# Start of a gated cross-attention and memory layer on one core: first entry's tokens normalised and turned around the plan, head 0 and 1's loads and splits in another order

## The chip, the cores and the metric

One Trainium2 chip, one of its cores. The time is the device time of one execution of the whole program in microseconds; lower is better.

## What is computed

A batch of two entries of 512 tokens of width 1024 attends to 1024 context rows of its own entry with 32 heads of 128, and a small memory layer with a router follows. The mask lets every row of entry b see the context keys from a length of that entry on, the same keys for all its rows. The change lies in the attention's start; the memory layer is `_L0_ffn_ref` of the reference, and is left out here.

```python
def _L0_xattn_ref(hidden_q, hidden_kv, attention_mask, position_bias, Wq, Wk, Wv, Wo):
    q = (hidden_q @ Wq).reshape(b, lq, h, dh)
    k = (hidden_kv @ Wk).reshape(b, lk, h, dh)
    v = (hidden_kv @ Wv).reshape(b, lk, h, dh)
    score = jnp.einsum('bqhd,bkhd->bhqk', q, k) * scale + position_bias
    score = jnp.where(mask, score, neg_inf)
    probs = jax.nn.softmax(score, axis=-1)
    ctx = jnp.einsum('bhqk,bkhd->bqhd', probs, v).reshape(b, lq, h * dh)
    return ctx @ Wo
...
x = x + jnp.tanh(g_xattn[0]) * _L0_xattn_ref(_layernorm(x), ctx_4096, mask_BxSxS2_bk0, fside, Wq, Wk, Wv, Wo)
x = x + jnp.tanh(g_ffn[0]) * _L0_ffn_ref(_layernorm(x), ...)
```

## The kernel before, in words

PE is TensorE, DVE VectorE, ACT ScalarE, POOL GpSimd; SP issues the DMAs, all on one queue and in the order in which they are written. Each engine runs its own hand-written list of instructions and waits on semaphores that the others raise.

**Plan.** The program has three bodies, chosen on the device. DVE reduces the whole mask (`mask_all`, 1 MB) to 32 grains of keys for each entry (L1797, `seen`), PE sums them over partitions (L2643), and 16 small DVE steps (L1800 to L1817) find where each entry's visible keys begin and which body fits. Each engine then waits for `plan_step`, reads the mode and branches. The profiled execution takes the tight body: 160 keys an entry from a window start, 320 columns for both entries together (`TC`).

**Precision.** Every fp32 operand of a large product is held as a high part (a copy by ACT, L2673, rounded to fp32r) and a low part (source less high part, by DVE, L1031 or L1032). A product is three passes: high by high, high by low, low by high. A projection is 8 chunks of the width by three passes, 24 products: `kq` part 0 is K (320 columns, L1858), parts 1 and 2 are Q of the first and second entry (512 columns, L2207), and `v_mms` is V (L1858 into `turn_ps`).

**Start of the tight body.** Tokens are normalised (statistics L1042 and L1043, `make_rstd` L1045, then `normal` on DVE, L1058) two tiles at a time into `xn_stage`; `start_group` on PE turns four 128x128 blocks of half a tile into a PSUM bank (L1844); ACT and DVE split the bank into `xnT_p` or `ctxT_n`. Groups 0 to 7 are the first entry, 8 to 13 the context (10 and 11 of 64 rows), 14 to 21 the second entry, and PE waits for the split of group k - 4 before it turns group k. Then come K and Q of the first entry after group 13, and Q of the second after group 21. In DVE's list Wk, Wq, Wv of head 0 and the second entry's statistics stand between (L1485 to L1515).

**Heads.** `head(g)` (PE L2273, DVE L1442, ACT L2985): scores of eight query tiles with three of V's products behind each; K of head g+1; V and the probabilities turned; first half of Q of head g+1; probabilities by V; second half of Q. On DVE each tile has `add_low` (L1401) and `score` (L1395), on ACT an exponential (L2949), then `share_p` (L1407 to L1414) and ACT's copy of V (`vT_all`). POOL adds the masking to the bias tiles (L945). Head 0 also splits Wk and Wq of head 1. Thirty-two heads follow one another, then Wo in three sweeps and the memory layer.

## Time and profile before

| | us |
|---|---|
| median of 3 runs (lowest, highest) | 1280.07 (1279.67, 1284.48) |
| the profiled execution | 1280.75 |
| its span, first to last instruction | 1278.9 |
| PE busy / DVE / ACT / POOL in the span | 1215.6 / 825.2 / 586.4 / 187.6 |
| mean granted TensorE clock, share of full | 0.981 |

In the profile times are from the first instruction. A timeline row merges instructions of one line that stand close together; the number after it in brackets is the engine's idle time before it and what ended that. L2673 and L1031 are lines of helpers that every split uses, so they are told apart by their tiles. The ends of PE's products are modelled. `x8` on turning rows are eight blocks, two groups.

### The profile page before, as it was taken

What the parts mean: (1) busy time and instruction counts of PE and PEld (TensorE: products, weight loads), DVE (VectorE), ACT (ScalarE), POOL (GpSimd) and SP (SyncE); (2) the same over time, 40 slices, a digit from 0 to 9 for tenths busy, and PEclk for the clock granted to TensorE, in tenths of its full rate; (3) what the DMA queues carried; (4) which work ended last, traced back from release to release, by engine and by line L of the source; (5) the groups of instructions that cost most, each with busy time, mean ns of one, the idle gap of its engine ahead of it and who ended that gap; (6) DMA issues with size and microseconds to landing.
All of it is one profiled execution on the core that took longest, in us unless ns stands there. A gap on an engine that the chain in (4) does not pass through costs nothing.

```text
span 1278.9 us, 19525 instructions
## 1 busy us (share of the span) xinstructions
PE 1215.6 (95%) x6463; PEld 1058.0 (83%) x6463; DVE 825.2 (65%) x1873; ACT 586.4 (46%) x1220; POOL 187.6 (15%) x283
## 2 busy tenths in 40 slices
PE   2799999999999999999999999799999999999986
PEld 2689889899899898898898898688888787788864
DVE  6777777777777777777777777522222664565465
ACT  2355555555555555555555555521111333453533
POOL 0112112112112112121121121000000051011022
PEclk9799999999999999999999999899999999999988
DMA  8244454454454453553553545665555576576613
GB/s 260 70 130 131 120 170 123 126 170 117 139 161 113 150 155 109 157 149 109 166 141 108 173 134 175 177 253 189 192 192 196 197 268 213 189 237 221 239 66 134
DMA packets 195761, 208.45 MB, mean 163 GB/s; under 512 B 14594, under 2 KB 146692, under 8 KB 195524
## 3 DMA queue, kind: packets, MB, share of 16 engines
q1 hardware_dynamic: 195652, 207.12, 51.5%
q8 instruction: 53, 0.87, 0.3%
q14 instruction: 56, 0.46, 0.1%
HBM read 169.33 MB, written 37.75 MB: 162 GB/s over the span
## 4 chain that ended last, share of the span: by engine, by line
PE 90%; DVE 5%; ACT 2%; DMA 1%; issue 1%; DVEq 0%; SPq 0%; ACTq 0%
PE proj_ps L2207 27%; PE turn_ps L2350 10%; PE score_ps L2350 10%; PE turn_ps L1858 9%; PE proj_ps L1858 8%; PE proj_ps L2350 3%; PE turn_ps L1844 3%; PE score_ps L1844 3%; PE proj_ps L2392 2%; PE head_ps L2269 2%; PE out_ps L2269 2%; PE out_ps L2350 2%; PE head_ps L2350 2%; PE score_ps L2243 1%; PE proj_ps L2328 1%
## 5 line engine op out<-in xcount | busy, mean ns | idle before, releaser
L1031 DVE TENSOR_TENSOR wo_n<-wo_in,wo_n 128x1024 fp32r<-128x1024 f32 x96 | 126.6, 1320 | 219.6 <-ACT wo_n L2673 219.4
L945 POOL TENSOR_TENSOR bias_n<-bias_n,hide_n 128x160 f32<-128x160 f32 x256 | 136.9, 559 | 653.0 <-DMA bias_n<-in_fside_Bx32xSxS_dram 601.0
L2673 ACT ACTIVATE wo_n<-wo_in 128x1024 fp32r<-128x1024 f32 x96 | 101.7, 1059 | 255.5 <-PE out_ps L2350 139.6
L2207 PE MATMUL proj_ps<-xnT_p,wq 128*128 128x512 f32 x768 | 182.5, 393 | 1.4 <-DVE xnT_p L1031 1.4
L2207 PE MATMUL proj_ps<-xnT_p,wq_odd 128*128 128x512 f32 x768 | 181.3, 392 | 0.3 <-DVE wq_odd L1031 0.3
L2207 PEld LDWEIGHTS proj_ps<-xnT_p,wq 128*128 128x128 f32 x768 | 143.9, 189 | 31.3 <-DVE xnT_p L1031 1.8
L2207 PEld LDWEIGHTS proj_ps<-xnT_p,wq_odd 128*128 128x128 f32 x768 | 143.0, 188 | 29.9 <-DVE wq_odd L1031 0.6
L1858 PE MATMUL turn_ps<-ctxT_n,wv 128*128 128x320 f32 x768 | 163.8, 322 | 0.0
L2949 ACT ACTIVATE probs_n<-probs_n,row 128x160 f32<-128x160 f32 x256 | 109.5, 428 | 111.3 <-DVE row L1395 108.1
L2350 PE MATMUL turn_ps<-wo_n,oT_in 128*128 128x512 f32 x576 | 149.0, 394 | 0.0
L2350 PE MATMUL score_ps<-wo_n,oT_in 128*128 128x512 f32 x576 | 146.3, 390 | 0.0
L2673 ACT ACTIVATE qT_p<-proj_ps 128x512 fp32r<-128x512 f32 x64 | 38.3, 598 | 197.5 <-PE proj_ps L2207 197.5
L2350 PEld LDWEIGHTS score_ps<-wo_n,oT_in 128*128 128x128 f32 x576 | 108.1, 188 | 22.9
L2350 PEld LDWEIGHTS turn_ps<-wo_n,oT_in 128*128 128x128 f32 x576 | 106.3, 188 | 22.6 <-issue 1.3
L1858 PE MATMUL proj_ps<-ctxT_n,wk 128*128 128x320 f32 x768 | 119.5, 312 | 1.4 <-DVE ctxT_n L1031 1.4
L1858 PEld LDWEIGHTS proj_ps<-ctxT_n,wk 128*128 128x128 f32 x768 | 115.4, 190 | 1.6 <-DVE ctxT_n L1031 1.6
L1858 PEld LDWEIGHTS turn_ps<-ctxT_n,wv 128*128 128x128 f32 x768 | 114.2, 189 | 0.0
L1401 DVE TENSOR_TENSOR bias_n<-score_ps,bias_n 128x160 f32<-128x160 f32 x128 | 41.2, 322 | 71.6 <-PE score_ps L2244 63.3
L966 POOL TENSOR_SCALAR hs_n<-hs_n,scal 128x1024 f32<-128x1024 f32 x8 | 23.2, 2906 | 413.2 <-PE proj_ps L2328 413.2
L1032 DVE SCALAR_TENSOR_TENSOR qT_p<-proj_ps,qT_p 128x512 fp32r<-128x512 f32 x64 | 44.3, 692 | 52.9 <-ACT qT_p L2673 50.1
L1031 DVE TENSOR_TENSOR pT_n<-turn_ps,pT_n 64x512 fp32r<-64x512 f32 (+1 forms) x96 | 65.9, 686 | 1.5
L2673 ACT ACTIVATE pT_n<-turn_ps 64x512 fp32r<-64x512 f32 (+1 forms) x96 | 53.5, 591 | 1.2 <-PE turn_ps L1844 0.7
(252 smaller groups left out, 1863.1 us busy)
## 6 DMA issues: line engine op xcount, KB each, us to landing
wo_in<-in_L_xattn_Wo_dram SPq DMA_DIRECT2D x96, 512.0 KB, 4.0
oT_dram<-oT_n SPq DMA_DIRECT2D x64, 512.0 KB, 3.9
bias_n<-in_fside_Bx32xSxS_dram SPq DMA_DIRECT2D x256, 80.0 KB, 2.1
raw<-in_L_xattn_Wk_dram SPq DMA_DIRECT2D x32, 512.0 KB, 5.1
raw<-in_L_xattn_Wq_dram SPq DMA_DIRECT2D x32, 512.0 KB, 5.6
raw_v<-in_L_xattn_Wv_dram SPq DMA_DIRECT2D x32, 512.0 KB, 4.0
oT_in<-oT_dram SPq DMA_DIRECT2D x32, 512.0 KB, 4.0
oT_in<-oT_dram SPq DMA_DIRECT2D x64, 256.0 KB, 2.7
```

The lines of the kernel that those rows point to most:

```text
L945: nc.gpsimd.tensor_tensor(bias_n[:, n, :], bias_n[:, n, :], hide_n[:, n, :], ALU.add).then_inc(bias_masked, 1)
L1031: return V.tensor_tensor(dst, src, hi.bitcast(F32), ALU.subtract)
L1032: return V.scalar_tensor_tensor(out=dst, in0=src, scalar=scale, in1=hi.bitcast(F32), op0=ALU.mult, op1=ALU.subtract)
L1401: V.tensor_tensor(bias_n[:, t, :], SCORE_BANKS[t % 4][:, KW:2 * KW], bias_n[:, t, :], ALU.add).then_inc(low_added, 1)
L1844: last = pe.transpose(dst[:, n * P:n * P + rows], blk, ident[0:rows, 0:rows])
L1858: return pe.matmul(dst[:, 0:cols.stop - cols.start], w[m][:, a, c * DH:(c + 1) * DH], src[:, b, c, cols], start=(n == 0), stop=(n == 3 * N ...
L2207: return pe.matmul(dst[:, 0:cols.stop - cols.start], weights[:, a, c * DH:(c + 1) * DH], src[:, b, c, cols], start=(n == 0), stop=(n == 3 ...
L2269: mm = pe.matmul(PV_BANKS[n // 2][:, :], v_n[:, a, 3 * (n // 2), :], pT_n[:, n, h, :], start=(n == 0 and (a, h) == PASSES[0]), stop=(n == ...
L2350: mm = pe.matmul(ACC_ALL[j][:, :], oT_in[:, k % 4, t // 2, a, t % 2 * P:(t % 2 + 1) * P], wo[k % 3][:, b, n * BANK:(n + 1) * BANK], start= ...
L2392: mm = pe.matmul(N_UNITS[u][:, 0:cols.stop - cols.start], wuT[:, a, c, u * P:(u + 1) * P], hT[:, b, c, cols], start=(c == 0 and n == 0), s ...
L2673: return A.activation(dst, src, ACT.Copy, scale=scale)
L2949: A.activation(probs_tile(t), probs_tile(t), ACT.Exp, bias=negmax_p[:, t:t + 1], scale=-1.0, accum_out=rowsum_p[:, t:t + 1]).then_inc(exp_ ...
```

## The change

- SP: x of the first entry is loaded ahead of `mask_all`; Wq, Wk and y of the second entry follow it, ahead of the wait for the plan. After the plan: context, the two masks, Wv, the eight bias tiles of head 0 (without their wait for group 13), then Wk, Wq and Wv of head 1. `mask_all` and the context's staging lie in other memory.
- Ahead of the branch: DVE makes the first entry's statistics and reciprocals before the plan, with one more step that gives -mean/std; ACT normalises with it (Identity with scale and bias); PE turns groups 0 and 1 before the sum of `seen` and 2 to 7 after it; DVE splits groups 0 to 7, Wq and Wk after the plan and before it reads the mode.
- Tight body: PE runs context groups 8 to 11, half of Q of the first entry, groups 12 and 13, the rest of Q, K, all of V, scores of tiles 0 and 1, groups 14 to 21 (in four other PSUM banks), scores 2 and 3, Q of the second entry. DVE takes the mask and the second entry's statistics between the splits; ACT normalises two of the second entry's tiles and DVE two, in place in `y`.
- Head 0 has only score tiles 4 to 7 left, and no V products; the splits of Wk and Wq of head 1 stand ahead of Q's second half.
- The other two bodies are edited to match, and this input doesn't run them.

The diff, cut to what the tight body runs (lines of context cut too):

```diff
@@ -155,7 +155,7 @@
     mask_in = at("mask_in", PT, [P, QT, SK], U8)
-    mask_all = at("mask_all", PT, [P, B, QT, SK], U8)
+    mask_all = at("mask_all", (KQ_K[0] + 4 * KB, 8 * KB), [P, B, QT, SK], U8)
     ctxT_p = at("ctxT_p", part(C, 0, 32), [P, 2, NC, B * QUARTER], F32R)
@@ -171,6 +171,7 @@
     xn_stage = at("xn_stage", PT, [P, 2, D])
+    stage_n = [at("stage_n", part(C, 24, 8), [P, 2, D]), stage_p[1]]
     hs1_paired = at("hs1_paired", part(X, 0, 16), [P, QT, D])
...
@@ -368,7 +375,8 @@
         norm_step = sem("norm_step")
-        STATS_STEPS, RSTD_STEPS = 3 * QT, 6
+        STATS_STEPS, RSTD_STEPS = 3 * QT, 7
+        LEAD = 2 * QT
         std_done = sem("std_done")
...
@@ -761,22 +771,19 @@
                 def load_ctx(tile, first, rows, b, key):
-                    sp.dma_start(stage_p[tile // 2][first:first + rows, tile % 2, :],
+                    sp.dma_start(stage_n[tile // 2][first:first + rows, tile % 2, :],
                                  ctx_rows[bass.ds(window_key[b] + (b * SK + key), rows), :]).then_inc(ctx_load[tile], DMA)
...
                 load_ctx(2, 0, P, 1, TAIL)
-                load_y(1)
-                load_weight_n("q", 0)
-                load_weight_n("v", 0)
                 for b in range(B):
                     sp.dma_start(mask_n[:, b * QT:(b + 1) * QT, :], mask_t[b][:, :, bass.ds(window_key[b], KW)]).then_inc(mask_load, DMA)
-                load_weight_n("k", 1)
-                when(start_lo, 14)
+                load_weight_n("v", 0)
                 for t in range(T):
                     load_bias(0, t)
+                load_weight_n("k", 1)
                 load_weight_n("q", 1)
...
@@ -893,9 +898,11 @@
             scalar_in(G_X, g_xattn, g_in)
+            load_x(0)
             sp.dma_start(mask_all[:, :, :, :], mask.rearrange("b (t p) k -> p b t k", p=P)).then_inc(mask_all_load, DMA)
+            load_weight("q", 0)
             load_weight("k", 0)
-            load_x(0)
+            load_y(1)
             sp.wait_ge(plan_step, PLANNED)
...
@@ -1052,6 +1059,9 @@
                 did(V.tensor_tensor(s(RSTD), s(R0), s(V3), ALU.mult))
+                if shift:
+                    did(V.scalar_tensor_tensor(out=s(V1), in0=moments[:, half * QT:half * QT + QT, 0], scalar=-1.0, in1=s(RSTD),
+                                               op0=ALU.mult, op1=ALU.mult), wait=False)
             def normalise(dst, src, half, t):
@@ -1061,6 +1071,11 @@
                 tile_stats(norm, probs, t, 0)
+
+            def lead_group(k):
+                dve.wait_ge(start_hi, k + 1)
+                dst = start_dst_n(k)
+                less(dst[:, LO], start_src_n(k), dst[:, HI]).then_inc(start_lo, 1)
             def head_out(g):
...
@@ -1365,26 +1377,16 @@
             def attend_tight():
-                count[0], norms[0] = INIT_STEPS, 0
-
-                def kq(g, part_):
-                    dve.wait_ge(kq_hi, 3 * g + part_ + 1)
+                count[0], norms[0] = INIT_STEPS, STATS_STEPS + RSTD_STEPS
+
+                def kq(g, part_, nth=None):
+                    dve.wait_ge(kq_hi, 3 * g + (part_ if nth is None else nth) + 1)
                     if part_ == 0:
...
                     ins.then_inc(kq_lo, 1)
-
-                def start_group(k):
-                    dve.wait_ge(start_hi, k + 1)
-                    dst = start_dst_n(k)
-                    less(dst[:, LO], start_src_n(k), dst[:, HI]).then_inc(start_lo, 1)
-
-                def normal(t):
-                    if t >= 2:
-                        dve.wait_ge(start_ps, 2 * (t - 1) + (6 if t >= QT + 2 else 0))
-                    normalise(xn_stage[:, t % 2, :], (y0, y)[t // QT][:, t % QT, :], t // QT, t % QT).then_inc(xn_done, 1)
                 def score(g, t):
@@ -1440,20 +1442,16 @@
                 def head(g, first, last):
-                    add_low(g, 0)
-                    for t in range(T):
+                    add_low(g, QT if first else 0)
+                    for t in range(QT if first else 0, T):
                         if t + 1 < T:
...
                         score(g, t)
-                        if first and t == 1:
-                            weight_n("k", 1)
                         if t == 5:
...
                     share_p(g, 1)
-                    if first:
-                        weight_n("q", 1)
                     def fill(n):
@@ -1482,37 +1480,33 @@
                         split_wo(2)
-                for t in range(QT):
-                    dve.wait_ge(x_load[t], DMA)
-                    tile_stats(norm, y0, t, 0)
-                weight_n("k", 0)
-                make_rstd(norm, 0, std_done, 1)
-                normal(0)
-                normal(1)
-                for t in range(QT):
-                    start_group(2 * t)
-                    start_group(2 * t + 1)
-                    if t + 2 < QT:
-                        normal(t + 2)
-                for k in range(8, 14):
-                    start_group(k)
-                weight_n("q", 0)
-                weight_n("v", 0)
-                kq(0, 0)
-                dve.wait_ge(y_load, DMA)
-                for t in range(QT):
-                    tile_stats(norm, y, t, 1)
-                make_rstd(norm, 1, std_done, 2)
-                kq(0, 1)
-                normal(QT)
-                normal(QT + 1)
+                for k in range(8, 12):
+                    lead_group(k)
                 dve.wait_ge(mask_load, DMA * B)
                 V.tensor_scalar(hide_n[:, :, :], mask_n[:, :, :], 0.0, MASKED, ALU.is_equal, ALU.mult).then_inc(hide_done, 1)
+                dve.wait_ge(y_load, DMA)
+                tile_stats(norm, y, 0, 1)
+                tile_stats(norm, y, 1, 1)
+                lead_group(12)
+                lead_group(13)
+                weight_n("v", 0)
+                tile_stats(norm, y, 2, 1)
+                kq(0, 1, 0)
+                tile_stats(norm, y, 3, 1)
+                make_rstd(norm, 1, std_done, 2, True)
+                kq(0, 0, 1)
+                for t in (2, 3):
+                    normalise(y[:, t, :], y[:, t, :], 1, t).then_inc(xn_again, 1)
+                for k in range(14, 22):
+                    lead_group(k)
+                add_low(0, 0)
                 for t in range(QT):
-                    start_group(14 + 2 * t)
-                    start_group(15 + 2 * t)
-                    if t + 2 < QT:
-                        normal(QT + t + 2)
+                    if t + 1 < QT:
+                        add_low(0, t + 1)
+                    score(0, t)
+                weight_n("k", 1)
+                weight_n("q", 1)
+                kq(0, 2)
                 run_tight(head)
...
@@ -1819,7 +1800,14 @@
             assert count[0] == INIT_STEPS
+            for t in range(QT):
+                x_stats(0, t)
+            make_rstd(norm, 0, std_done, 1, True)
             make_plan()
+            for k in range(LEAD):
+                lead_group(k)
+            weight("q", 0)
+            weight("k", 0)
             dve.wait_ge(gate_done, 1)
@@ -1857,6 +1845,21 @@
                                  start=(n == 0), stop=(n == 3 * NC - 1))
+
+            def lead_group(k):
+                if k >= 4:
+                    pe.wait_ge(start_lo, k - 3)
+                if 8 <= k < 14:
+                    j = (k - 8) // 2
+                    pe.wait_ge(ctx_load[j], DMA * (2 if j == 1 else 1))
+                    src = stage_n[j // 2][0:2 * TAIL if j == 1 else P, j % 2, :]
+                else:
+                    t = k // 2 if k < 8 else QT + (k - 14) // 2
+                    pe.wait_ge(*((xn_done, t + 1) if t < QT + 2 else (xn_again, t - QT - 1)))
+                    src = xn_stage[:, t % 2, :] if t < QT else y[:, t - QT, :]
+                c = 4 * (k % 2)
+                turn_blocks(start_bank_n(k), [src[:, (c + n) * P:(c + n + 1) * P] for n in range(4)],
+                            2 * TAIL if k in (10, 11) else P).then_inc(start_ps, 1)
             def out_group(g, i):
...
@@ -2215,26 +2220,11 @@
                         mm.then_inc(v_ps, 1)
-                def start_group(k):
-                    if k >= 4:
-                        pe.wait_ge(start_lo, k - 3)
-                    if 8 <= k < 14:
-                        j = (k - 8) // 2
-                        pe.wait_ge(ctx_load[j], DMA * (2 if j == 1 else 1))
-                        src = stage_p[j // 2][0:2 * TAIL if j == 1 else P, j % 2, :]
-                    else:
-                        t = k // 2 if k < 8 else QT + (k - 14) // 2
-                        pe.wait_ge(xn_done, t + 1)
-                        src = xn_stage[:, t % 2, :]
-                    c = 4 * (k % 2)
-                    turn_blocks(START_PAIRED[k % 4], [src[:, (c + n) * P:(c + n + 1) * P] for n in range(4)],
-                                2 * TAIL if k in (10, 11) else P).then_inc(start_ps, 1)
-
                 def scores(g, t, first):
...
                     if t == 0 and first:
-                        pe.wait_ge(start_lo, 22)
+                        pe.wait_ge(start_lo, 14)
                     if t >= 4:
@@ -2271,9 +2261,10 @@
                 def head(g, first, last):
-                    for t in range(T):
+                    for t in range(QT if first else 0, T):
                         scores(g, t, first)
-                        v_mms(g, range(3 * t, 3 * t + 3))
+                        if not first:
+                            v_mms(g, range(3 * t, 3 * t + 3))
                     def fill(n):
@@ -2292,16 +2283,28 @@
                     fill(2)
-                for k in range(14):
-                    start_group(k)
+                for k in range(8, 12):
+                    lead_group(k)
+                pe.wait_ge(start_lo, 8)
+                for n in range(3 * NC, 9 * NC // 2):
+                    kq(0, n, (None, None, None))
+                lead_group(12)
+                lead_group(13)
+                for n in range(9 * NC // 2, 6 * NC):
+                    kq(0, n, (None, None, None))
                 pe.wait_ge(start_lo, 14)
-                for n in range(6 * NC):
+                for n in range(3 * NC):
                     kq(0, n, (None, None, None))
+                v_mms(0, range(3 * NC))
+                scores(0, 0, True)
+                scores(0, 1, True)
                 for k in range(14, 22):
-                    start_group(k)
+                    lead_group(k)
                 pe.wait_ge(start_lo, 22)
+                scores(0, 2, True)
+                scores(0, 3, True)
                 for n in range(6 * NC, 9 * NC):
-                    kq(0, n, (None, None, (kq_lo, 1)))
+                    kq(0, n, (None, None, (kq_lo, 2)))
                 run_tight(head)
...
@@ -2639,9 +2642,13 @@
             pe.wait_ge(dve_step, INIT_STEPS)
+            pe.wait_ge(ident_done, 2)
+            lead_group(0)
+            lead_group(1)
             pe.wait_ge(seen_done, B)
             pe.matmul(out_ps[:, 0:B * NG], ones[:, :], seen[:, :, :].rearrange("p b n -> p (b n)"), start=True, stop=True).then_inc(seen_ps, 1)
-            pe.wait_ge(ident_done, 2)
+            for k in range(2, LEAD):
+                lead_group(k)
             pe.wait_ge(plan_step, PLANNED)
@@ -2671,6 +2678,21 @@
                 return A.activation(dst, src, ACT.Copy, scale=scale)
+
+            def std_of(b, n):
+                act.wait_ge(norm_step, n)
+                A.activation(token[:, STD, b * QT:(b + 1) * QT], var_of(b), ACT.Sqrt, bias=scal[:, EPS_C:EPS_C + 1]).then_inc(std_done, 1)
+
+            def normal(t):
+                act.wait_ge(norm_step, (t // QT + 1) * (STATS_STEPS + RSTD_STEPS))
+                if 2 <= t < QT:
+                    act.wait_ge(start_ps, 2 * (t - 1))
+                A.activation(xn_stage[:, t % 2, :] if t < QT else y[:, t - QT, :], (y0, y)[t // QT][:, t % QT, :], ACT.Identity,
+                             bias=token[:, V1, t:t + 1], scale=token[:, RSTD, t:t + 1]).then_inc(xn_done, 1)
+
+            def lead_group(k):
+                act.wait_ge(start_ps, k + 1)
+                copy(start_dst_n(k)[:, HI], start_src_n(k)).then_inc(start_hi, 1)
             def weight(m, g, free):
...
@@ -2923,18 +2943,14 @@
                 count[0] = 0
-                def kq(g, part_):
-                    act.wait_ge(kq_ps, 3 * g + part_ + 1)
+                def kq(g, part_, nth=None):
+                    act.wait_ge(kq_ps, 3 * g + (part_ if nth is None else nth) + 1)
                     act.wait_ge(score_done, T * g)
...
                     ins.then_inc(kq_hi, 1)
-
-                def start_group(k):
-                    act.wait_ge(start_ps, k + 1)
-                    copy(start_dst_n(k)[:, HI], start_src_n(k)).then_inc(start_hi, 1)
                 def out_n(g, b):
@@ -2984,13 +3000,9 @@
                     kq(g, 2)
-                    for t in range(T):
+                    for t in range(QT if first else 0, T):
                         exp(g, t)
-                        if first and t == 0:
-                            weight_n("k", 1)
                     vT_all(g)
-                    if first:
-                        weight_n("q", 1)
                     def fill(n):
@@ -3019,21 +3031,20 @@
                         split_wo(2)
-                def std_of(b):
-                    act.wait_ge(norm_step, STATS_STEPS + b * (STATS_STEPS + RSTD_STEPS))
-                    A.activation(token[:, STD, b * QT:(b + 1) * QT], var_of(b), ACT.Sqrt, bias=scal[:, EPS_C:EPS_C + 1]).then_inc(std_done, 1)
-
-                weight_n("k", 0)
-                std_of(0)
-                for k in range(14):
-                    start_group(k)
-                weight_n("q", 0)
+                for k in range(8, 14):
+                    lead_group(k)
                 weight_n("v", 0)
-                kq(0, 0)
-                std_of(1)
-                kq(0, 1)
+                kq(0, 1, 0)
+                kq(0, 0, 1)
+                std_of(1, 2 * STATS_STEPS + RSTD_STEPS)
+                normal(QT)
+                normal(QT + 1)
                 for k in range(14, 22):
-                    start_group(k)
+                    lead_group(k)
+                weight_n("k", 1)
+                for t in range(QT):
+                    exp(0, t)
+                weight_n("q", 1)
                 run_tight(head)
...
@@ -3313,6 +3317,16 @@
                 run_paired(act, head)
+            std_of(0, STATS_STEPS)
+            normal(0)
+            normal(1)
+            for t in range(QT):
+                lead_group(2 * t)
+                lead_group(2 * t + 1)
+                if t < 2:
+                    normal(t + 2)
+            weight("q", 0, (kq_ps, 0))
+            weight("k", 0, (kq_ps, 0))
             act.wait_ge(plan_step, PLANNED)
```

## Rows read from the trace of the kernel before

**Rows 1.** The page: busy tenths of PE in 40 slices.
```profile
PE   2799999999999999999999999799999999999986
```

**Rows 2.** Chain of waits, 84 to 170 us: start us, us, what.
```profile
93.63 0.14 PE score_ps L2243
...
117.22 0.15 PE score_ps L2243
```

**Rows 3.** Timeline to 24 us: start, length, engine, line, op, out<-in, count.
```profile
1.19 0.42 SPq L896 DMA_DIRECT2D mask_all<-in_mask_BxSxS_bk_dram  x1
...
7.32 2.34 DVE L1797 TENSOR_REDUCE seen<-mask_all 128x32 f32<-128x1024 int32 x2 [6.29 <-DMA mask_all<-in_mask_BxSxS_bk_dram]
...
9.81 0.66 PE L2643 MATMUL out_ps<-seen,ones 128*128 128x64 f32 x2 [9.81 <-DVE seen L1797]
...
13.79 0.16 DVE L1817 TENSOR_TENSOR plan<-found 128x1 int32<-128x1 f32 x1
...
14.82 1.06 ACT L2673 ACTIVATE wk<-raw 128x1024 fp32r<-128x1024 f32 x1 [11.18 <-DVE plan L1817]
...
14.98 1.29 DVE L1042 BATCH_NORM_STATS2 stats<-probs 128x6 f32<-128x512 f32 x2 [1.03 <-issue]
...
15.89 1.28 ACT L3024 ACT_TABLE_LOAD   x1
...
16.17 1.96 SPq L764 DMA_DIRECT2D stage_p<-in_ctx_dram  x4
...
20.48 0.21 DVE L1043 BATCH_NORM_AGGREGATE moments<-stats 128x2 f32<-128x12 f32 x1
...
21.86 0.16 DVE L1048 TENSOR_SCALAR token<-moments 128x4 f32<-128x4 f32 x1
...
23.07 1.53 DVE L1058 TENSOR_SCALAR xn_stage<-probs,moments,token 128x1024 f32<-128x1024 f32 x2
```

**Rows 4.** Timeline, 23 to 78 us, as above.
```profile
23.93 1.97 PE L1844 MATMUL score_ps<-ident,xn_stage 128*128 128x128 f32 x8 [13.46 <-DVE xn_stage L1058]
...
30.05 1.06 PE L1844 MATMUL turn_ps<-ident,xn_stage 128*128 128x128 f32 x8 [0.33 <-DVE xn_stage L1058]
...
31.34 1.29 DVE L1031 TENSOR_TENSOR xnT_p<-turn_ps,xnT_p 128x512 fp32r<-128x512 f32 x2 [0.17 <-ACT xnT_p L2673]
...
35.95 5.32 PE L1858 MATMUL proj_ps<-ctxT_n,wk 128*128 128x320 f32 x24 [1.41 <-DVE ctxT_n L1031]
...
37.29 1.22 DVE L1031 TENSOR_TENSOR wv<-raw_v,wv 128x1024 fp32r<-128x1024 f32 x1
...
41.11 5.63 PE L2207 MATMUL proj_ps<-xnT_p,wq 128*128 128x512 f32 x24
...
50.89 1.94 PE L1844 MATMUL turn_ps<-ident,xn_stage 128*128 128x128 f32 x8 [4.15 <-DVE xn_stage L1058]
...
60.52 7.07 PE L2207 MATMUL proj_ps<-xnT_p,wq 128*128 128x512 f32 x24 [1.41 <-DVE xnT_p L1031]
...
72.80 0.41 PE L2243 MATMUL turn_ps<-kT_n,qT_p 128*128 128x320 f32 x1 [1.01 <-DVE row L1395]
...
76.87 0.63 ACT L2673 ACTIVATE vT<-turn_ps 128x256 f32<-128x256 f32 x2
```

**Rows 5.** DMA issues, 0 to 90 us: count, KB each, median us to landing.
```profile
y<-in_x_dram SPq DMA_DIRECT2D x1, 2048.0 KB, 11.2
...
stage_p<-in_ctx_dram SPq DMA_DIRECT2D x2, 512.0 KB, 4.9
```

**Rows 6.** Windows: length, busy PE, PEld, DVE, ACT, POOL, clock, DMA, GB/s.
```profile
12.00:14.00 2.00, 0.00 (x0) 0.00 (x0) 1.64 (x10) 0.00 (x0) 0.00 (x0) 1.00 0.57 227
...
24.00:26.00 2.00, 2.00 (x10) 2.00 (x11) 0.88 (x2) 0.66 (x2) 0.00 (x0) 1.00 1.02 412
...
36.00:38.00 2.00, 2.00 (x8) 2.00 (x9) 1.85 (x2) 1.06 (x2) 0.00 (x0) 0.51 0.24 61
...
50.00:52.00 2.00, 1.11 (x6) 1.15 (x7) 2.00 (x4) 0.00 (x0) 0.00 (x0) 0.50 0.00 0
```

77 lines of the change are left out of this document (29 added, 48 removed).

## The prediction

> **What bounds the kernel now.** I read the page first: of the 40 slices PE is short of seven tenths only in the first, and nearly all others stand at nine [rows 1]. Then the chain of waits in order of time: head 1's first score product starts at 93.63 us and head 2's at 117.22, so a head takes 23.59 us, and in the chain between them only PE stands [rows 2]. From head 1 on PE sets the pace, and the change leaves each later head as it is. So the question is only when head 1 starts.
>
> The timeline of that stretch shows where. The mask lands 6.0 us after its issue, the plan is finished at 13.95, and only then do the first entry's statistics begin, though x, mask and Wk have left the queue by 14 us [rows 3, 6]. PE gets its first tokens at 23.93, then turns 14 groups at the pace of DVE, projects K and half of Q, and waits again until 50.85 while DVE makes the second entry's statistics. Eight groups follow, 50.89 to 60.5, then Q's other half, which ends at 67.59 [rows 4]. Call that end E. Head 0 then takes 93.63 - 67.59 = 26.0 us to head 1's first score.
>
> **The change, step by step.** I make a new timetable from the durations of these rows; all times are us of the profiled span.
>
> 1. *Loads.* x (2 MB) goes ahead of the mask (1 MB). Mask, Wk and x are 3.67 MB, and the last of them move in 12 to 14 us [rows 6]; x and mask are 3.15 MB, so the mask lands near 12 rather than at 7.2. x's tiles land from about 5 to 9. Wq, Wk and all of y (2 MB) stand behind the mask and in front of the plan's wait on SP: 6.3 MB at the 0.3 to 0.4 TB/s of the busy windows [rows 6] are through by about 21.
> 2. *Statistics before the plan.* Four tiles take 14.98 to 20.69, 1.4 us each, and the steps from variance to reciprocal 1.2 us plus one more of 0.2 for the shift [rows 3]. Begun at 5 and held by the last tile of x, they end at 12.5. ACT then writes the tokens (1.05 us a tile, by its 128x1024 copy) instead of DVE, which loses four normalisations of 0.8 us and two of y's [rows 3].
> 3. *The plan.* The reductions take 2.34 us from 12.5. PE turns two groups first: tokens at 13.6, 8 blocks 1.97, so the sum of `seen` starts at 15.6 instead of 14.9 and the plan takes 4.14 us more as before (9.81 to 13.95): done at 19.8, 5.8 us later than before [rows 3, 4].
> 4. *Rest of the first entry.* DVE's eight low halves wait behind the plan: 8 x 0.64 = 5.1, held a little by PE's 0.24 us a block: 25.3. Two weight splits at 1.23 give 27.9, the reading of the mode 1.03 (13.95 to 14.98): 28.9 [rows 3, 4]. The context is issued 2.2 us after the plan as now, at 22.0, and needs 4.9 us [rows 3, 5]: it lands by 27.6 and is hidden.
> 5. *DVE after that.* Context groups 0-3 (2 x 0.64 + 2 x 0.37) 2.0; mask 0.8; two tiles' statistics 2.8; two groups 1.3; Wv 1.2; a tile 1.4; Q's low half 0.7; a tile 1.4; reciprocals 1.5; K's low half 0.5. Sum 13.6, from the durations of the same instructions in the timeline [rows 3, 4] (those of 0.4 to 0.8 us are 2.7 of it): 42.5. *PE in the same time:* Q's first half from 29.3 (5.6 warm to 7.1 part cold) with two groups inside (1.0), K 3.7, V as much: 43.3 to 45 [rows 4]. The two run level. Take 44.0, and 44.5 after the score products of tiles 0 and 1 (0.23 each).
> 6. *The second entry's groups.* ACT's two tokens are done at 43.4 and 44.4, DVE's two beside them. The eight groups took 9.6 us (50.89 to 60.52), with DVE's other two normalisations among them [rows 4]. Now DVE's pace alone gives 0.5 + 0.6 + 8 x 0.68 = 6.5, and PE's at the lower clock 8 x 0.96 + 1.3 = 9.0: done between 51.0 and 53.5. I take 52.0, as PE works without a long gap from 29 on, unlike before.
> 7. *Q's other half.* Scores 2 and 3, 0.45, then 5.6 to 7.1; with 6.3, E = 58.8, against 67.59.
> 8. *Head 0.* The 26.0 are 2.4 above a later head's 23.59: waits on the bias (1.0 in one row, [rows 4]) and on head 1's splits, which stood in head 0 and now run under Q's half (2.1 on ACT, 2.5 on DVE). I leave 0.5 of them. V's 24 products (3.8 here) and four score pairs (0.9) have gone: 23.6 - 4.7 = 18.9. Waits that come: the scores of tile 4 have nothing in front of them, so PE stands through the split of Q on ACT and DVE (0.6 + 0.7 and hand-over, 1.4); and K of head 1 (3.5) is shorter than the chain of scores and exponentials up to V's copy, which ended at 77.5, 10 us after Q's half [rows 4], and by my count 6.8 us after it now: 0.9. So 18.9 + 0.5 + 2.3 = 21.7, and head 1 starts at 80.5.
>
> The gain is 93.6 - 80.5 = 13.1. The profiled execution took 1280.75 (span 1278.9 plus 1.85 around it), 0.7 over the median of the runs, 1280.07. 1280.75 - 13.1 = 1267.6, and 1267.0 from the median; I say 1267.3. Covers: the bias loads move behind Wv and are wanted only at 51, and POOL's eight additions (4 us) lie there too; if that cover were gone, those 4 us. Head 1's Wk and Wq are loaded 15 us before they are split. A table load on ACT (1.28, [rows 3]) may appear at the square root of the second entry, since the first is now ahead of the branch: 0 to 1.3 us; I take none, since DVE's chain is as late as ACT's there.
>
> No row shows Identity. If it needed a table of its own it would cost the 1.28 us of [rows 3] in step 2, which step 3 would pass on whole; I take none, the nearest row being V's copy right behind Exp, which started with no load and no idle time [rows 4].
> The Trainium skill ("ScalarE: Activation LUTs", section on table sets) says that cheap functions such as identity and copy stand in every set. The trace agrees for the copy [rows 4]; for Identity no run shows it yet.
>
> **The rivals.**
 (The record says 1.00 in 24 to 26, though a block took 0.24 us there against 0.12 at 30.05, so it was low then too.) In the new order gaps come at 18 to 20, 24 to 26 and between groups. K, V and both halves fully cold would cost 96 products at twice the time, near 16 us over warm, but DVE's chain covers part of it, and 2.3 are already in. One more half and the groups cold (1.5 + 1.5 + 2) gives a gain of 8: 1272.
> The Trainium skill ("TensorE: Matmul & The Clock Gate", section on HAM oscillation) describes the same: gaps amid bursts bring the half rate back, each burst starting slow. The trace agrees in the low clock behind the gap that ended at 50.9 [rows 6].
> *B, the loads share the engines instead of following one another.* y's 2 MB took 11.2 us from issue [rows 5], long enough at the rates of [rows 6] for twice that, so what was issued behind it moved with it. Against it: the mask, issued first, landed 6.0 us later with 2.5 MB of Wk and x right behind it [rows 3]. If the mask were to land with Wq, Wk and y at about 20, everything after it shifts by 8: 1275.6.
> *C, better than forecast.* Everything warm and the groups at DVE's pace: E = 51.0 + 0.45 + 5.6 = 57.0 and a plan 2 us earlier because x lands sooner: gain 17, 1263.5.
> *D, slower.* The low clock lasts from the groups through head 0: its 18 us of K, Q, turns and sums become some 34, and with A's loss the gain of 13 is used up and about 8 lost: 1288. It decides once more than 13 us are added by cold products. Against it: PE brought the clock back within each long run of products: K's 24 took 5.32 us from a 0.51 start, Q's next 24 were at full rate [rows 4].
> *E, the gain is not there,* since DVE's chain simply moves: the plan comes 5.8 us later, and if DVE were late by as much again in front of the second entry's reciprocals (splits and statistics held by y or Wv), 13.1 - 9 = 4: 1276.
>
> **How the numbers follow.** Forecast (1264.5 to 1270.5) 0.60; C 0.12; A 0.14; B and E 0.10; D 0.04. For 8 in 10 the range takes C and A in and reaches toward B: 1262 to 1275. 0.5% is 6.4 us, about what a measurement of this kernel can tell from no change: faster means below 1273.7, which holds the forecast, C and A: 0.87; within 0.09; slower 0.04.
>
> **What would show it.** Right: the mask's reduction near 12.5, the plan near 20, turned tokens before it, Q's first half near 29, K and V ended near 44, the last group split by 52, Q's end near 59, head 1's first score near 80.5, and then 23.6 us a head as before. Wrong: `seen` late (B), 512-column products at 0.43 us in both halves (A), DVE idle on y or Wv before 42 (E), a gap ahead of head 0's turned V much over 1 us.

## The result and the profile after

| | before | changed |
|---|---|---|
| median of the first comparison (lowest, highest), 4 runs each | 1282.07 (1279.67, 1284.48) | 1267.81 (1263.91, 1269.89) |
| the profiled execution | 1280.75 | 1269.89 |
| its span | 1278.9 | 1268.1 |
| second comparison, 9 and 4 runs | 1281.54 | 1268.32 |

The ratio is 0.9887, 95% interval 0.9867 to 0.9907; the second comparison gives 0.9905 (0.989 to 0.992). The medians lie 14.3 and 13.2 us apart. Forecast were 1267.3 us and a gain of 13.1.

The page of the changed kernel, PE in 40 slices, to be held against [rows 1]:

```profile
PE   3899999999999999999999999799999999999985
```

The chain of waits in order of time, as in [rows 2]: head 1's first score product starts at 80.11 us instead of 93.63, and head 2's follows 23.58 us later, as before.

```profile
80.11 0.15 PE score_ps L2233
...
103.69 0.15 PE score_ps L2233
```

The timeline of the start (start, length, engine, line, operation, output and input, count, idle time before and what ended it) answers to [rows 3] and [rows 4]:

```profile
5.32 1.29 DVE L1049 BATCH_NORM_STATS2 stats<-probs 128x6 f32<-128x512 f32 x2 [4.29 <-DMA probs<-in_x_dram]
...
13.01 2.34 DVE L1778 TENSOR_REDUCE seen<-mask_all 128x32 f32<-128x1024 int32 x2
...
13.13 2.37 ACT L2690 ACTIVATE xn_stage<-probs,token 128x1024 f32<-128x1024 f32 x2 [1.30 <-DVE token L1063]
...
14.51 1.94 PE L1832 MATMUL score_ps<-ident,xn_stage 128*128 128x128 f32 x8 [14.51 <-ACT xn_stage L2690]
...
20.10 0.16 DVE L1798 TENSOR_TENSOR plan<-found 128x1 int32<-128x1 f32 x1
...
21.04 1.71 PE L1832 MATMUL score_ps<-ident,xn_stage 128*128 128x128 f32 x8 [2.73 <-DVE xnT_p L1038]
...
26.07 1.23 DVE L1038 TENSOR_TENSOR wq<-raw,wq 128x1024 fp32r<-128x1024 f32 x1 [0.25 <-ACT wq L2680]
...
27.46 1.21 PE L1832 MATMUL score_ps<-ident,stage_n 128*128 128x128 f32 x8 [3.00 <-DMA stage_n<-in_ctx_dram]
...
29.64 5.49 PE L2212 MATMUL proj_ps<-xnT_p,wq 128*128 128x512 f32 x12
...
35.80 2.98 PE L2212 MATMUL proj_ps<-xnT_p,wq 128*128 128x512 f32 x12
...
36.27 1.29 DVE L1038 TENSOR_TENSOR ctxT_n<-score_ps,ctxT_n 128x512 fp32r<-128x512 f32 x2 [2.00 <-ACT ctxT_n L2680]
...
38.61 3.68 PE L1846 MATMUL proj_ps<-ctxT_n,wk 128*128 128x320 f32 x24
...
44.14 0.48 DVE L1038 TENSOR_TENSOR kT_n<-proj_ps,kT_n 128x320 fp32r<-128x320 f32 x1
...
45.65 0.31 PE L2233 MATMUL score_ps<-kT_n,qT_p 128*128 128x320 f32 x1
...
46.13 0.60 PE L1832 MATMUL proj_ps<-ident,y 128*128 128x128 f32 x4
...
51.59 0.68 DVE L1038 TENSOR_TENSOR xnT_p<-out_ps,xnT_p 128x512 fp32r<-128x512 f32 x1
...
52.33 0.42 PE L2233 MATMUL turn_ps<-kT_n,qT_p 128*128 128x320 f32 x1 [1.74 <-DVE xnT_p L1038]
...
52.91 5.67 PE L2212 MATMUL proj_ps<-xnT_p,wq 128*128 128x512 f32 x24
```

and in a narrower window:

```profile
59.99 0.41 PE L2233 MATMUL score_ps<-kT_n,qT_p 128*128 128x320 f32 x1 [1.41 <-DVE qT_p L1039]
...
65.22 0.66 PE L1832 MATMUL score_ps<-ident,vT 128*128 128x128 f32 x4 [0.42 <-ACT vT L2680]
```

What to see, in order. The statistics run from 5.3 us, when the first tile of x has landed, and the mask is reduced at 13.01, when DVE has done with the reciprocals. PE turns from 14.51, ahead of the plan (20.26). It then stands 2.73 us until DVE comes back from the plan to the first split, and 3.00 for the context. The first 12 products of Q take 5.49 us, the next 12 take 2.98. DVE waits 2.00 for groups 12 and 13. K's low half is written at 44.14 to 44.62, the eight groups run from 46.13 to DVE's last split at 52.27, Q's second half ends at 58.59, and PE waits 1.41 for its split and 0.42 for V's copy.

The windows (length, busy us of PE, PEld, DVE, ACT, POOL, granted clock, DMA share, GB/s), against [rows 6]:

```profile
22.00:24.00 2.00, 2.00 (x11) 2.00 (x10) 1.96 (x4) 1.44 (x3) 0.00 (x0) 0.50 0.32 45
...
28.00:30.00 2.00, 2.00 (x14) 1.57 (x13) 1.68 (x4) 1.81 (x4) 0.00 (x0) 0.56 1.17 265
...
30.00:32.00 2.00, 2.00 (x6) 1.52 (x6) 2.00 (x6) 0.13 (x1) 0.00 (x0) 0.50 1.12 273
...
46.00:48.00 2.00, 2.00 (x19) 1.80 (x17) 0.68 (x2) 1.87 (x4) 0.00 (x0) 1.00 0.00 0
...
54.00:56.00 2.00, 2.00 (x11) 1.64 (x10) 1.39 (x3) 2.00 (x8) 0.49 (x1) 1.00 0.35 90
```

The clock is 0.50 at 22 to 24, behind PE's wait, 0.50 to 0.56 in 28 to 34 (1.2 instead of 2.4 GHz), and 1.00 from 36 us on through the second entry's groups and Q. What the record shows ahead of its first fall has to be held against the products: it has 1.00 at 14 to 16 too, but the eight blocks at 14.51 took 1.94 us, as the eight at 22.55 did (1.92) with 0.50 granted. So below the length of the products decides, and the granted clock stands beside it.

### The profile page after: what moved, and what is told of

It is laid out like the page before. It is cut to its first block, busy times and chain, and to the rows that moved or that the text cites. A ratio compares the mean times of both kernels' runs of the same rounds, so it can differ in the third digit from the quotient of the medians.

```text
span 1268.1 us, 19528 instructions
## 1 busy us (share of the span) xinstructions
PE 1214.5 (96%) x6463; PEld 1055.2 (83%) x6463; DVE 822.2 (65%) x1869; ACT 593.4 (47%) x1226; POOL 185.9 (15%) x283
## 4 chain that ended last, share of the span: by engine, by line
PE 90%; DVE 2%; DMA 1%; ACT 1%; issue 1%; SPq 0%; DVEq 0%; ACTq 0%
PE proj_ps L2212 27%; PE turn_ps L2353 10%; PE score_ps L2353 10%; PE turn_ps L1846 9%; PE proj_ps L1846 7%; PE proj_ps L2353 3%; PE score_ps L1832 2%; PE turn_ps L1832 2%; PE proj_ps L2395 2%; PE head_ps L2259 2%; PE out_ps L2259 2%; PE out_ps L2353 2%; PE head_ps L2353 2%; PE score_ps L2233 1%; PE proj_ps L2331 1%; PE head_ps L2385 1%
## 5 line engine op out<-in xcount | busy, mean ns | idle before, releaser
L2212 PEld LDWEIGHTS proj_ps<-xnT_p,wq_odd 128*128 128x128 f32 x768 | 143.0, 188 | 29.3
```

The lines of the kernel that those rows point to most:

```text
L2212: return pe.matmul(dst[:, 0:cols.stop - cols.start], weights[:, a, c * DH:(c + 1) * DH], src[:, b, c, cols], start=(n == 0), stop=(n == 3 ...
```

## The experiments

Unless it says otherwise, each is one edit of the changed kernel. The mark by which they are read is the start of K of head 2: the first of 24 products on the third head's K, 99.06 us in the kernel before and 85.54 in the changed one. It is less disturbed than the whole time, because what follows it is the same work in all of them. It still scatters: a second profile of the changed kernel (below) has it at 84.51. So differences at the mark are given against both, and where a small one matters a shorter stretch inside the start is compared.

```profile
99.06 3.69 PE L1858 MATMUL proj_ps<-ctxT_n,wk 128*128 128x320 f32 x24
```

```profile
85.54 3.69 PE L1846 MATMUL proj_ps<-ctxT_n,wk 128*128 128x320 f32 x24
```

**The mask ahead of x.**

```diff
+            sp.dma_start(mask_all[:, :, :, :], ...).then_inc(mask_all_load, DMA)
             load_x(0)
-            sp.dma_start(mask_all[:, :, :, :], ...).then_inc(mask_all_load, DMA)
```

> The changed kernel with the mask loaded ahead of x again; Wq, Wk and y stay behind both. Measure: the start of head 1's first score product, 80.11 us in the changed kernel. My theory (all before the branch is one DVE chain held by the last tile of x): the mask lands at 7 to 8 us, the last x tile near 12 instead of 9.5, DVE's order puts the statistics ahead of the mask, so the reduction of the mask starts near 15.3 instead of 13.01, the plan ends near 22.6, and head 1 starts 2.3 us later, at 82.4. Rival (the plan waits for the mask, so an early mask gives an early plan): plan before 20.3 and head 1 at or before 80.1. Rival (slack behind the plan takes it up): plan late, head 1 within 0.7 us of 80.1.

```profile
8.56 1.29 DVE L1049 BATCH_NORM_STATS2 stats<-probs 128x6 f32<-128x512 f32 x2 [7.53 <-DMA probs<-in_x_dram]
...
15.79 2.34 DVE L1778 TENSOR_REDUCE seen<-mask_all 128x32 f32<-128x1024 int32 x2
```

```profile
88.19 3.68 PE L1846 MATMUL proj_ps<-ctxT_n,wk 128*128 128x320 f32 x24
```

The mask's reduction starts 2.8 us later, the plan ends at 23.0, the mark is 2.65 us later than in the first profile and 3.7 than in the second; 2.3 was forecast. Both rivals fall: the mask lies there from 7.2 us on and DVE doesn't come to it. Of the first theory one half holds, that all before the branch is one chain of DVE. The other half doesn't: the last tile of x holds nothing. DVE waits for the first tile (until 8.56 here, until 5.32 in the changed kernel) and from then on its own statistics set the pace; for a later tile it waited 0.33 us in all in the changed kernel and not at all here. The whole time of the single execution was 1271.47.

**The plan first.** The lead is undone, the later order stays.

```diff
-            load_x(0)
             sp.dma_start(mask_all ...)
+            load_x(0)
...
+            make_plan()
             for t in range(QT):
                 x_stats(0, t)
             make_rstd(norm, 0, std_done, 1, True)
-            make_plan()
```

PE's sum of `seen` also stands ahead of groups 0 and 1.

> The changed kernel with the part 'first entry's tokens turned while the plan is made' undone: mask loaded ahead of x, DVE makes the plan first and then the first entry's statistics, PE sums before it turns. All later reorderings stay. Mark: K of head 2, 85.54 us. My theory: plan at 14.0, statistics 14 to 19.7, reciprocals to 21.2, tokens at 22.4, PE and DVE through the eight groups at 30.5, Wq and Wk at 33, against 28.44 in the changed kernel; the context waits ready, so the mark comes 4.5 to 5.2 us later, at 90.4. Rival (a plan 6 us earlier frees the context and the weights, and the chain recovers half): mark at 87.5 to 88.5. Rival (the lead gives all of the gain): mark at 97 or later.

```profile
32.38 1.22 DVE L1038 TENSOR_TENSOR wk<-raw,wk 128x1024 fp32r<-128x1024 f32 x1
```

```profile
32.60 2.98 PE L2212 MATMUL proj_ps<-xnT_p,wq 128*128 128x512 f32 x12 [0.78 <-DVE wq L1038]
```

```profile
88.87 3.68 PE L1846 MATMUL proj_ps<-ctxT_n,wk 128*128 128x320 f32 x24
```

The mark is 3.3 us later (4.4 against the second profile), less than the forecast 4.5 to 5.2. DVE's chain was as late as forecast: Wk's low half was done at 33.60 instead of 28.44, 5.2 us. But PE's first 12 products of Q took 2.98 us, not 5.49, so it was PE that waited (1.00 us, ahead of K) and not DVE, and the last group was only 1.86 us late (2.8 against the second profile); then the clock fell to 0.50 from 56 us and Q's second half ended another 1.6 later. The lead is thus worth 5.2 us of DVE's chain, of which the clock hid a part in this execution. The rival by which the early plan frees something comes near in number (it said 87.5 to 88.5), but what was won back was PE's clock, not an earlier context or weight; the third rival, that the lead is all of the gain, falls.

**y behind the plan.**

```diff
             load_weight("k", 0)
-            load_y(1)
...
+                load_y(1)
                 load_weight_n("v", 0)
```

> The changed kernel with the load of the second entry's tokens put back behind the plan, after the context and the masks. Mark: K of head 2, 85.54 us. My theory: y is issued near 25.5 and lands near 36.8 (11.2 us from issue in the kernel before), DVE's statistics of it start there instead of at 31.36, 2.0 us of that is taken by DVE's wait at 36.27, so the mark comes 3.3 us later, at 88.9; Wv, behind y, lands a little late but is not last. Rival (y shared the queue with x and the mask and so held up the plan; without it the plan is earlier): plan by 19.3, mark at 85.5 or earlier.

```profile
87.55 3.69 PE L1848 MATMUL proj_ps<-ctxT_n,wk 128*128 128x320 f32 x24
```

The mark is 2.0 us later (3.0 against the second profile); 3.3 was forecast. The plan ends at 20.04, between the 20.26 and 19.88 of the changed kernel's two profiles: y behind the mask does not hold up the mask, so the rival falls. DVE waited 4.15 us for y and began its statistics at 36.13, and PE waited 1.72 us for the last context group ahead of K. The mechanism holds; the size was a little too large.

**The sum of `seen` first.**

```diff
+            pe.wait_ge(seen_done, B)
+            pe.matmul(out_ps[:, 0:B * NG], ones[:, :], seen..., start=True, stop=True).then_inc(seen_ps, 1)
             lead_group(0)
             lead_group(1)
-            pe.wait_ge(seen_done, B)
-            pe.matmul(out_ps[:, 0:B * NG], ones[:, :], seen..., start=True, stop=True).then_inc(seen_ps, 1)
```

> The changed kernel with PE's sum of the mask's grains ahead of groups 0 and 1 instead of behind them. Mark: the start of K of head 2, 85.54 us in the changed kernel. My theory: PE stood in the way of the plan (the reduction ended at 15.35, PE turned until 16.25), so the plan ends 0.6 to 0.9 us earlier, at 19.3, and the DVE chain with it: mark at 84.8. Rival (the context, which PE waited for until 27.46, or PE's own turning takes it back): plan earlier but the mark within 0.3 us of 85.5.

```profile
84.32 3.69 PE L1846 MATMUL proj_ps<-ctxT_n,wk 128*128 128x320 f32 x24
```

From the start of the mask's reduction to the end of the plan it is 6.63 us (12.74 to 19.37), against 7.25 and 7.24 in the two profiles of the changed kernel: the edit gives the plan 0.6 us, the low end of the forecast. The mark is 1.2 us earlier than in the first profile and 0.2 than in the second, so how much of the 0.6 arrives is not settled by this run.

**V's products back in head 0.**

```diff
-                v_mms(0, range(3 * NC))
...
-                        if not first:
-                            v_mms(g, range(3 * t, 3 * t + 3))
+                        v_mms(g, range(6 * (t - QT), 6 * (t - QT) + 6) if first else range(3 * t, 3 * t + 3))
```

> The changed kernel with head 0's 24 V products taken out of the start and put behind the score products of tiles 4 to 7, six behind each; nothing else moved. My theory: in the start PE runs level with DVE, so taking 3.7 us of V away brings the first score product forward only to K's low half, about 1.0 us, and the end of the second entry's Q by 0.6 to 1.0; head 0 grows by 3.8 us of products of which 0.9 to 1.3 cover the wait for V's copy: head 1 starts 2.0 us later, at 82.1 (81.5 to 82.8). Rival (V's time was hidden at neither place, it only moves): 80.1. Rival (V was wholly free in the start): the end of Q stays at 58.6 and head 1 starts at 83 or later.

```profile
44.22 0.54 PE L2233 MATMUL score_ps<-kT_n,qT_p 128*128 128x320 f32 x1 [2.38 <-DVE kT_n L1038]
```

```profile
88.24 3.68 PE L1846 MATMUL proj_ps<-ctxT_n,wk 128*128 128x320 f32 x24
```

The start gives nothing back: PE stands 2.38 us for K's low half where V was, the last split still ends at 52.3, Q's second half starts at 52.91 and the scores of tile 4 at 59.99, as in the first profile of the changed kernel. From those scores to the mark it is 28.25 us instead of 25.55. So V costs nothing in the start and 2.7 us in head 0, where 1.1 of its 3.8 cover the wait for its copy. Head 1 starts at 82.81, at the edge of what I had forecast (81.5 to 82.8) and just under the third theory's 83. In mechanism the third theory holds: my 0.6 to 1.0 us of PE time that would come back was wrong.

**Head 1's splits back in head 0.**

```diff
                     score(0, t)
-                weight_n("k", 1)
-                weight_n("q", 1)
...
+                        if first and t == QT + 1:
+                            weight_n("k", 1)
...
+                    if first:
+                        weight_n("q", 1)
```

and the same on ACT.

> The changed kernel with the splits of head 1's Wk and Wq put back into head 0, as in the kernel before (Wk amid the scores, Wq behind the shares of the probabilities). My theory: nothing covers them there, since V's products are gone: K of head 1 waits for Wk's low half and Q for Wq's, head 1 starts 1.7 us later (1.2 to 2.7), at 81.8, and a wait of PE on wk or wq_odd of over 0.5 us appears. Rival (ACT and DVE have room in head 0): within 0.4 us of 80.1.

```profile
64.24 5.65 PE L1848 MATMUL proj_ps<-ctxT_n,wk 128*128 128x320 f32 x24 [2.92 <-DVE wk L1038]
```

```profile
89.79 3.68 PE L1848 MATMUL proj_ps<-ctxT_n,wk 128*128 128x320 f32 x24
```

From the scores of tile 4 (60.05) to the mark it is 29.74 us instead of 25.55: 4.2, more than twice the forecast. K of head 1 waits 2.92 us for Wk, as forecast in kind. What I had not counted is the clock: it is 0.50 in 62 to 68, and the 24 products of K take 5.65 us after that wait instead of 3.7, which adds 1.9. Without that the splits cost 2.3.

**The same edit alone on the kernel before.** DVE and ACT split Wk and Wq of head 1 right behind group 21.

```diff
                     if t + 2 < QT:
                         normal(QT + t + 2)
+                weight_n("k", 1)
+                weight_n("q", 1)
                 run_tight(head)
```

> The kernel before with one part of the change alone: ACT and DVE split head 1's Wk and Wq ahead of head 0, right behind the second entry's last group. Mark: K of head 2, 99.06 us in the kernel before. My theory: in the old order these splits cost PE three waits in head 0, 1.0 on the bias's tile, 0.3 and 0.3; they now run under Q's half (7 us): mark at 97.4 (97.0 to 98.0). If undoing the same edit in the changed kernel (4.2 us) measured its worth alone, the mark would be at 94.8. Rival (head 0 of the old order covers them with V's products): 99.0.

```profile
95.93 3.68 PE L1856 MATMUL proj_ps<-ctxT_n,wk 128*128 128x320 f32 x24
```

The mark is 3.1 us earlier, but not all of it is the edit's: K of head 0 ran 1.5 us faster in this execution (3.78 for 24 products against 5.32), and Q's second half slower. From head 0's first score product to the mark it was 29.34 us against 31.63, so the edit is worth 2.3, a little more than the 1.1 to 2.1 that I had forecast, and all of PE's waits in head 0 are gone. That is the same 2.3 as in the new order once the slower products of K are taken off; in both profiles of the old order the clock is 1.00 in head 0. So the two experiments give no sign that V's products beside the scores cover the splits. They differ by the clock, which fell behind the one long wait (2.92) and not behind the three short ones (1.01, 0.33 and 0.34).

**Keeping PE's clock, two waits.** 13 products that nobody reads.

```diff
             for k in range(2, LEAD):
+                if k == 4:
+                    for n in range(5):
+                        pe.matmul(head_ps[:, 0:P], ones[:, :], ones[:, :], start=True, stop=True)
                 lead_group(k)
+            for n in range(8):
+                pe.matmul(head_ps[:, 0:P], ones[:, :], ones[:, :], start=True, stop=True)
```

> The changed kernel plus 13 small products of ones by ones (128 columns, into a bank that nobody reads): 5 before PE waits at group 4, and 8 after group 7, in the stretch where PE stood 2.7 and 3.0 us. They compute nothing that is used. My theory (PE's clock fell to 0.50 because of those gaps, and Q's first 12 products took 5.49 us for it against 2.98 for the next 12): the clock stays at 1.00 in 28 to 34, the 12 products take about 2.8, the second entry's chain comes forward by 2.0 us and head 1 starts at 78.1. Rival 1 (the clock rises but DVE's chain sets the pace): 12 products in 2.8, head 1 within 0.5 us of 80.1. Rival 2 (the clock has nothing to do with the gaps): 12 products in 5.5, head 1 at 80.1 to 80.7.

```profile
50.79 7.31 PE L2212 MATMUL proj_ps<-xnT_p,wq 128*128 128x512 f32 x24
```

```profile
84.94 3.69 PE L1846 MATMUL proj_ps<-ctxT_n,wk 128*128 128x320 f32 x24
```

Half of it came. The clock was 1.00 in 20 to 26, where it had been 0.50 in the middle, and still fell at 28, with 1.89 us of the wait for the context left open; Q's first 12 products took 4.20 us. The last split was done 2.1 us earlier, as forecast (1.2 against the second profile), and then Q's second half took 7.31 us instead of 5.67: the clock was 0.50 in 52 to 54, behind PE's wait of 1.73 for the last splits, a wait behind which it had stayed at 1.00 in the changed kernel. The mark is 0.6 us earlier than in the first profile and 0.4 later than in the second, and the second profile has Q's first 12 products at 4.24 without any unused product. So this run by itself doesn't show what the fill is worth.

**Keeping it in all four waits,** with the sum first.

```diff
                 if k == 4:
-                    for n in range(5):
+                    for n in range(10):
...
-            for n in range(8):
+            for n in range(14):
...
+                for n in range(7):
+                    pe.matmul(proj_ps[0][:, 0:P], ones[:, :], ones[:, :], start=True, stop=True)
                 pe.wait_ge(start_lo, 22)
...
+                    for n in range(5 if first else 0):
+                        pe.matmul(proj_ps[1][:, 0:P], ones[:, :], ones[:, :], start=True, stop=True)
```

> The changed kernel with the sum of the mask's grains first and with unused products of ones in all four waits of PE in the start (10 ahead of group 4, 14 behind group 7, 7 ahead of scores 2 and 3, 5 behind the second entry's Q). They compute nothing that is used. Mark: K of head 2, 85.54 us in the changed kernel. My theory: the clock stays at 1.00 from 18 us on, Q's first 12 products take 2.8 instead of 5.49, Q's second half 5.6 and not 7.31 as where only the first two waits were filled: 1.2 from the sum's place and 2.1 from the clock, mark at 82.3, and the time 3 us (2 to 5) below the changed kernel in the median. Rival (the clock falls at 28 or 50 anyway): mark at 83.5 to 84.5 and the time within 1.5 us of the changed kernel's.

```profile
22.00:24.00 2.00, 2.00 (x21) 2.00 (x19) 1.20 (x2) 1.83 (x4) 0.00 (x0) 1.00 0.70 233
...
28.00:30.00 2.00, 2.00 (x11) 1.63 (x10) 2.00 (x5) 0.76 (x3) 0.00 (x0) 1.00 1.16 280
...
30.00:32.00 2.00, 2.00 (x14) 1.74 (x14) 1.97 (x5) 0.39 (x1) 0.49 (x1) 1.00 0.51 131
...
46.00:48.00 2.00, 2.00 (x19) 1.96 (x18) 2.00 (x4) 2.00 (x4) 0.00 (x0) 1.00 0.04 8
...
54.00:56.00 2.00, 1.79 (x13) 1.48 (x12) 0.66 (x1) 0.60 (x1) 0.45 (x2) 1.00 0.00 0
```

```profile
17.30 1.91 PE L1832 MATMUL turn_ps<-ident,xn_stage 128*128 128x128 f32 x8
...
28.09 3.04 PE L2212 MATMUL proj_ps<-xnT_p,wq 128*128 128x512 f32 x12
```

```profile
81.51 3.68 PE L1846 MATMUL proj_ps<-ctxT_n,wk 128*128 128x320 f32 x24
```

The granted clock is 1.00 in every window from 16 us on. By the products it is full from the third pair of groups on: the eight blocks at 17.30 still took 1.91 us, the eight at 21.53 took 1.04. Q's first 12 products take 3.04 us, and the mark is at 81.51, 4.0 and 3.0 us earlier than in the two profiles of the changed kernel and 0.8 better than forecast. Timed in the same rounds: median 1265.13 (1262.39 to 1266.57), ratio to the kernel before 0.9873 (0.9856 to 0.989), against 1268.32 and 0.9905 (0.989 to 0.992) for the changed kernel: 3.2 us faster than it, 0.6 or less of it by the sum's place, and the lowest median on record.

> The changed kernel once more, timed in more rounds, to size the gain and its scatter. My theory: the start gives 13.5 us, and what single executions show more or less of is the phase of PE's clock in the start and at the end of the heads: median 12 to 15 us below the kernel before, single runs within 4 us of their median. Rival (the profiled execution's 10.8 us is the true gain, the rest was scatter of few runs): 10 to 11.5 us.

```profile
27.10 1.94 PE L1833 MATMUL score_ps<-ident,stage_n 128*128 128x128 f32 x8 [2.76 <-DMA stage_n<-in_ctx_dram]
...
35.37 1.29 DVE L1039 TENSOR_TENSOR ctxT_n<-score_ps,ctxT_n 128x512 fp32r<-128x512 f32 x2 [0.74 <-ACT ctxT_n L2681]
```

The changed kernel's second comparison: 1268.32 (1267.44 to 1270.12), 13.2 us under the kernel before. Its second profile has the mark at 84.51 and a span of 1265.6, 13.3 under the kernel before. So the gain of 10.8 in the first profile is the low end of the scatter, and the first theory holds.

This second profile also shows what the start owes to the clock by chance. The blocks at 27.10 ran at the half rate (1.94 us for eight), but it came up during Q: the first 12 products took 4.24 us instead of 5.49, DVE waited 0.74 for groups 12 and 13 instead of 2.00, and K's low half was done at 43.72 instead of 44.62. The twelve profiles of the new order fall into two groups. In the eight in which PE waited 1.9 to 3.2 us for the context, Q's first 12 products took 4.20 to 5.49 us; in the four in which it didn't wait for the context ("plan first", the two with all waits filled, and the normalisations on DVE) they took 2.98 to 3.05.

**The normalisations back on DVE.**

```diff
             make_rstd(norm, 0, std_done, 1, True)
+            for t in range(2):
+                normalise(xn_stage[:, t, :], y0[:, t, :], 0, t).then_inc(xn_done, 1)
             make_plan()
             for k in range(LEAD):
                 lead_group(k)
+                if k in (1, 3):
+                    t = 2 + k // 2
+                    dve.wait_ge(start_ps, 2 * (t - 1))
+                    normalise(xn_stage[:, t % 2, :], y0[:, t, :], 0, t).then_inc(xn_done, 1)
```

ACT's four are taken out.

> The changed kernel with the first entry's four normalisations put back from ACT to DVE: two ahead of the mask's reduction, two amid the first entry's groups. Mark: K of head 2, 85.54 us. My theory (DVE is the chain from the first tile of x to the last group): all four lie on it, 4 x 0.8 = 3.2 us, less 0.4 because DVE writes a tile in 0.8 where ACT needs 1.2: mark at 88.3 (87.7 to 88.9). Rival (PE's turning, not DVE, is the chain behind the plan): only the two ahead of the plan count, mark at 87.1.

```profile
84.63 3.69 PE L1852 MATMUL proj_ps<-ctxT_n,wk 128*128 128x320 f32 x24
```

```profile
29.27 1.22 DVE L1038 TENSOR_TENSOR wk<-raw,wk 128x1024 fp32r<-128x1024 f32 x1
...
35.95 1.23 DVE L1038 TENSOR_TENSOR ctxT_n<-score_ps,ctxT_n 128x512 fp32r<-128x512 f32 x2
```

My theory missed: the mark is 0.9 us earlier than in the first profile and 0.1 later than in the second, not 2.8 later. DVE was 2.1 us late at Wk (30.49 against 28.44). But the 12 products of Q, at full clock here, took 3.02 us, and DVE went from its statistics into group 12 at 35.95 without the wait of 2.00 that the changed kernel has there. Whether DVE or PE is last at that point depends on the clock, so the experiment was repeated where the clock is held.

```diff
-                    for n in range(10):
+                    for n in range(16):
```

(and the edit above, in the kernel that fills all four waits)

> The kernel of warm_all (unused products keep PE's clock up) with the first entry's four normalisations on DVE again, as in norm_on_dve; 16 unused products instead of 10 ahead of group 4. Mark: K of head 2, 81.51 us in warm_all, 84.63 in norm_on_dve, 85.54 in the changed kernel. My theory: in norm_on_dve Wk's low half came 2.1 us later, and DVE's wait of 2.0 for groups 12 and 13, which the cold products of Q cause, took it up; with the clock kept that wait is 0.2 or less, so the mark comes 2.1 us (1.6 to 2.8) after warm_all's, at 83.6. Rival (the normalisations were never on the path): mark within 0.5 us of 81.5.

```profile
84.02 3.69 PE L1852 MATMUL proj_ps<-ctxT_n,wk 128*128 128x320 f32 x24
```

The mark is 2.5 us later than in the kernel with the filled waits, as forecast (1.6 to 2.8), and a stretch inside the start says the same: Wk's low half is done at 29.99 instead of 27.57, K's at 43.43 instead of 40.97. With the clock held, DVE is the chain and the normalisations lie on it. In the changed kernel DVE waits for groups 12 and 13 (2.00 and 0.74 us in its two profiles), so there a part of them is hidden.

## Why the prediction came out as it did

The time (1267.81 against 1267.3) and the start of head 1 (80.11 against 80.5) were forecast within their error, and so was the sign. Step by step it looks less even:

| | forecast, us | profile after, us |
|---|---|---|
| mask's reduction starts | 12.5 | 13.01 |
| plan done | 19.8 | 20.26 |
| first entry's low halves done | 25.3 | 25.82 |
| Wk's low half done | 27.9 | 28.44 |
| mode read, first context split starts | 28.9 | 28.76 |
| Q's first half starts | 29.3 | 29.64 |
| K's low half done | 42.5 | 44.62 |
| scores of tiles 0 and 1 done | 44.5 | 46.3 |
| last group split | 52.0 | 52.27 |
| Q's second half ends (E) | 58.8 | 58.59 |
| from E to head 1 | 21.7 | 21.5 |

- **Steps 1 to 4** (loads, statistics, plan, first entry) held to half a us. The mask and the plan came 0.5 late. Step 2 had the statistics held by the last tile of x, and they weren't: DVE had them at 5.32 to 11.49 at its own pace and with its steps to the reciprocal was done at 13.09. The mode cost 0.32 at most and not 1.03 (DVE stood 0.32, and what ended that was ACT's copy); and ACT needs 1.19 us a tile for Identity and not the 1.05 of its copy. Identity brought no table load, on the first entry or, inside the branch, at the second square root; the only loads in the start are the two that stood there already and Exp's. Experiment "mask ahead of x" confirms that DVE's chain and not the mask holds this part, "plan first" its worth of 5.2 us on DVE, and "y behind the plan" that y costs the plan nothing and is worth 2 to 3.
- **Step 5 failed in its PE half.** I let Q's first half run in 5.6 to 7.1 us; its two parts took 5.49 and 2.98, 8.5 in all, at a clock of 0.50 to 0.56 in 28 to 34, and DVE waited 2.0 behind it. That is rival A for 12 products, 2.1 us at K's low half (7.2 in all and 1.2 in the second profile). I had priced gaps as a rival, though the wait of 3.0 for the context, which I called hidden in step 4, was one of them. It wasn't hidden from PE. Groups 8 to 11 stand ahead of Q, so Q began at 29.64, though Wq's low half was ready at 27.30: up to 2.3 us of PE's time, beside the 2.5 that the slower products cost. By these rows, and this is an estimate, taking away either alone would have been about enough to end DVE's wait of 2.0. The clock's part is shown by the filled waits; no run moved the context alone.
- **Step 6 gave it back.** The groups took 46.13 to 52.27, 6.1 us, DVE's pace at the full clock; I had taken 7.5 between the two clocks. The scores were done 1.8 late, the groups took 1.4 less, and the two errors cancel to 0.3 us. That is luck, and the kept-clock runs show it: with the clock held, and the sum first, the last split is done near 48.4 instead of 52.27.
- **Steps 7 and 8** held in their sums. Q's half took 5.5 in the chain where I had 6.3, and V's copy kept PE waiting for 0.42 and not 0.9. Of the 2.4 us above a later head I had let 1.9 go with head 1's splits and the bias; "the same edit alone" makes the splits 2.3 by themselves. "Splits late" makes them 4.2, of which 1.9 is K at the lower clock.
- **The rivals.** A happened for half of Q. B fell (mask landed 9.7 us after an issue at 3.08, at 12.8, 0.2 before DVE came to it, and y behind it cost nothing). C did not come by itself; with the clock held and the sum first the gain was 16.4, near C's 17. D did not come: the clock was 1.00 in head 0. E fell.
- **Behind the mark.** In the first profile 13.5 us of gain had become 10.8 at the end: 1.2 more in the heads and 1.6 behind the last K, where PE waited 2.7 us instead of 0.8 for the memory layer's first weight, which landed 8.0 us after its issue instead of 6.1. In the second profile that wait was 0.3 us. Over all profiles the stretch behind the mark takes 1179.8 and 1180.4 us in the two kernels of the old order and 1181.1 to 1183.4 in the twelve of the new one. So behind the mark every profile of the new order is 0.7 to 3.6 us longer than those of the old. What takes this is open: there are only two profiles of the old order, and no run looked for it.

The Trainium skill ("ScalarE: Activation LUTs", table sets) says that identity is in every set: the runs agree, with no load ahead of it. The Trainium skill ("TensorE: Matmul & The Clock Gate", HAM oscillation) describes how a PE that waits between short bursts falls back to the half rate and starts each burst slowly: the runs agree in Q's first 12 products, 4.20 to 5.49 us behind a wait for the context and 3.04 with the waits filled. Filling them was worth 3.0 to 4.0 us at the mark, of which the place of the sum has 0.6 at most.

## What to carry to other kernels

When two engines run level in a forecast, price the clock of PE as part of the chain and not as a rival beside it: a wait can nearly double the time of the next dozen products on top of its own length (5.49 us against 2.98 here), and cheap products that nobody reads, put into every wait of a sparse start, are worth a try (3.2 us here, 0.6 or less of it another edit's). Take the clock out before you compare what one edit is worth in two kernels: the same two splits cost 2.3 us in the one and 4.2 in the other, and 1.9 of that was 24 products that ran slower behind the wait. And a single profile of such a start is good to about 1 us: a stretch inside it tells apart what the mark can't, and the mark what the whole time can't.

## What was not expected

- Filling some of the waits can move the loss: with two filled the last split was 2.1 us earlier and Q's second half 1.6 us longer.
- PE's wait of 1.73 to 1.74 us ahead of scores 2 and 3 was followed by a clock of 1.00 in the changed kernel and of 0.50 with two waits filled (52 to 54 us), though the wait was the same. No run shows why.
- Moving work onto the engine that seemed to be last cost nothing in one execution (84.63 at the mark, against 85.54 and 84.51), with Q's first 12 products at the full rate (3.02 us) and no wait of DVE behind them; with the clock held throughout it cost 2.5.
